# Scores for a row maximum: two row strips of TensorE, and two PSUM banks handled as one tile

### Which function is being tuned?

```python
scores = jnp.einsum('bhqd,bhkd->bhqk', Q, K) / scale
weights = jax.nn.softmax(scores, axis=-1)
attn = jnp.einsum('bhqk,bhkd->bhqd', weights, V)
```

### What was edited?

The scores for the maximum are computed from the high parts of q and k alone, over 32 rows instead of 96. Keys 0 to 511 of a unit's pair and keys 512 to 1023 become two strips: the first half of all keys lies in one strip of 32 partitions of a new tile `ka`, the second half in the next 32, and q's high part lies in both strips of a new tile `qa`; two heads share one such tile. The two matmuls of a unit read different strips and write the two banks of one tile `ps_a`. One semaphore says that both are full, one that both are free; one maximum covers 1024 elements, and one copy moves the row of 1024. Four further loads per head fill the strips. The scores of `ps_b` are computed as before.

```diff
+        ka = [t.sb(f"ka{i}", [P, TK // 2], F32R) for i in range(HU // 2)]
+        qa = [t.sb(f"qa{i}", [P, S], F32R) for i in range(HU // 2)]
-        mx = t.sb("mx", [P, NA, 2])
+        mx = t.sb("mx", [P, NA])
-        ps_a = [t.ps(f"ps_a{i}", [P, WA // 2]) for i in range(2)]
+        ps_a = t.ps("ps_a", [P, 2, WA // 2])
+        a_loaded = t.sems("a_loaded", HU)
+        A_LOADS = 4
+        def strip(u, i):
+            r = 64 * (u % 2) + HD * i
+            return slice(r, r + HD)
...
             def load(b, h, u):
+                for i in range(2):
+                    r = strip(u, i)
+                    half = kh[b, bass.ds(h * HD, HD), i * (KG // 2):(i + 1) * (KG // 2), :]
+                    sp.dma_start(ka[u // 2][r, :].rearrange("r (g t) -> r g t", t=G).bitcast(F32),
+                                 half.bitcast(F32)).then_inc(a_loaded[u], 16)
+                    sp.dma_start(qa[u // 2][r, :].rearrange("r (g t) -> r g t", t=G).bitcast(F32),
+                                 qh[b, bass.ds(h * HD, HD), :, :].bitcast(F32)).then_inc(a_loaded[u], 16)
...
                     if a == 0:
-                        pe.wait_ge(loaded[u], 16 * LOADS * j + 16 * LOADS)
+                        pe.wait_ge(a_loaded[u], 16 * A_LOADS * j + 16 * A_LOADS)
                     qt, kc = divmod(a, NKC)
+                    if not isinstance(at, int) or at > 0:
+                        pe.wait_ge(a_free, at)
                     for i in range(2):
-                        if not isinstance(at, int) or at > 0:
-                            pe.wait_ge(a_free[i], at)
-                        k = kc * WA + i * (WA // 2)
-                        pe.matmul(ps_a[i][:, :], qst[u][0:96, qt * P:(qt + 1) * P], kst[u][0:96, k:k + WA // 2],
-                                  start=True, stop=True).then_inc(a_full[i], 1)
+                        r, k = strip(u, i), kc * (WA // 2)
+                        mm = pe.matmul(ps_a[:, i, :], qa[u // 2][r, qt * P:(qt + 1) * P], ka[u // 2][r, k:k + WA // 2],
+                                       start=True, stop=True)
+                    mm.then_inc(a_full, 1)
...
+                    if s == 0:
+                        pe.wait_ge(loaded[u], 16 * LOADS * j + 16 * LOADS)
...
-                for i in range(2):
-                    act.wait_ge(a_full[i], (j * HU + u) * (NA + 1) + (NA + 1))
-                    act.copy(qst[u][96:97, i * HALF:(i + 1) * HALF], ps_a[i][0:1, :]).then_inc(a_free[i], 1)
+                act.wait_ge(a_full, (j * HU + u) * (NA + 1) + (NA + 1))
+                act.copy(qst[u][96:97, :], ps_a[0:1, :, :].rearrange("p i k -> p (i k)")).then_inc(a_free, 1)
...
-                    for i in range(2):
-                        dve.wait_ge(a_full[i], n * (NA + 1) + (a + 1))
-                        dve.tensor_reduce(mx[:, a, i:i + 1], ps_a[i][:, :], X, ALU.max).then_inc(a_free[i], 1)
+                    dve.wait_ge(a_full, n * (NA + 1) + (a + 1))
+                    dve.tensor_reduce(mx[:, a:a + 1], ps_a[:, :, :].rearrange("p i k -> p (i k)"), X, ALU.max).then_inc(a_free, 1)
```

More of the change, by code:

```diff
@@ L710, in attention @@
         preset, loaded = t.sem("preset"), t.sems("loaded", HU)
-        a_full, a_free, negm_done = t.sems("a_full", 2), t.sems("a_free", 2), t.sem("negm_done")
+        a_full, a_free, negm_done = t.sem("a_full"), t.sem("a_free"), t.sem("negm_done")
         b_full, exp_done, p_used = t.sems("b_full", 2), t.sems("exp_done", 2), t.sems("p_used", PR)
@@ L812, in unit @@
                             k = i * (NQ // 2) + q
-                            mm = pe.matmul(ps_a[i][0:1, q * P:(q + 1) * P], negm[:, k:k + 1], identb[:, :], start=True, stop=True)
-                        mm.then_inc(a_full[i], 1)
+                            mm = pe.matmul(ps_a[0:1, i, q * P:(q + 1) * P], negm[:, k:k + 1], identb[:, :], start=True, stop=True)
+                    mm.then_inc(a_full, 1)
                 else:
                     if a == 0:
-                        pe.wait_ge(loaded[u], 16 * LOADS * j + 16 * LOADS)
+                        pe.wait_ge(a_loaded[u], 16 * A_LOADS * j + 16 * A_LOADS)
                     qt, kc = divmod(a, NKC)
+                    if not isinstance(at, int) or at > 0:
+                        pe.wait_ge(a_free, at)
                     for i in range(2):
-                        if not isinstance(at, int) or at > 0:
-                            pe.wait_ge(a_free[i], at)
-                        k = kc * WA + i * (WA // 2)
-                        pe.matmul(ps_a[i][:, :], qst[u][0:96, qt * P:(qt + 1) * P], kst[u][0:96, k:k + WA // 2],
-                                  start=True, stop=True).then_inc(a_full[i], 1)
+                        r, k = strip(u, i), kc * (WA // 2)
+                        mm = pe.matmul(ps_a[:, i, :], qa[u // 2][r, qt * P:(qt + 1) * P], ka[u // 2][r, k:k + WA // 2],
+                                       start=True, stop=True)
+                    mm.then_inc(a_full, 1)
             def with_v(j, u, s):
@@ L839, in step @@
                 if s == 0:
-                    for i in range(2):
-                        pe.wait_ge(a_free[i], n * (NA + 1) + (NA + 1))
+                    pe.wait_ge(a_free, n * (NA + 1) + (NA + 1))
                 if s < NK:
@@ L924, in unit @@
                 if a < NA:
-                    for i in range(2):
-                        dve.wait_ge(a_full[i], n * (NA + 1) + (a + 1))
-                        dve.tensor_reduce(mx[:, a, i:i + 1], ps_a[i][:, :], X, ALU.max).then_inc(a_free[i], 1)
-                else:
-                    for i in range(2):
-                        dve.wait_ge(a_free[i], n * (NA + 1) + NA)
-                    dve.tensor_reduce(negm[:, :], mx[:, :, :].rearrange("p (q c) i -> p q (c i)", c=NKC), X, ALU.max,
+                    dve.wait_ge(a_full, n * (NA + 1) + (a + 1))
+                    dve.tensor_reduce(mx[:, a:a + 1], ps_a[:, :, :].rearrange("p i k -> p (i k)"), X, ALU.max).then_inc(a_free, 1)
+                else:
+                    dve.wait_ge(a_free, n * (NA + 1) + NA)
+                    dve.tensor_reduce(negm[:, :], mx[:, :].rearrange("p (q c) -> p q c", c=NKC), X, ALU.max,
                                       negate=True).then_inc(negm_done, 1)
```

### What did one profiled run look like?

How to read it: one execution, slowest core, us unless ns; L and a number is a source line. 1 busy time by engine, 2 the same in 40 slices (tenths; PEclk the granted TensorE clock), 3 DMA queues, 4 the chain that set the end, 5 groups by cost and what they waited for, 6 DMA issues and landing times. The chain is left out here.

```text
span 4557.5 us, 42321 instructions
## 1 busy us (share of the span) xinstructions
PE 3765.0 (83%) x13984; PEld 2085.9 (46%) x13984; DVE 2183.5 (48%) x3521; ACT 1343.4 (29%) x1566; POOL 1627.9 (36%) x1629
## 2 busy tenths in 40 slices
PE   7996799998889898499999687879954847659887
PEld 5775433333677333233333366633322524425554
DVE  3233565563454554565555356665533345343412
ACT  1011155554121355044454311125511112102121
POOL 1111000000000000178888567552126777777400
PEclk9998799999899899789999888989977567566766
DMA  5444422221323322443232254442126222222200
GB/s 162 127 132 122 116 42 42 42 42 56 120 86 108 70 56 49 126 88 85 67 81 68 87 165 127 145 100 67 42 100 172 56 74 64 58 76 58 59 0 9
DMA packets 358531, 381.37 MB, mean 84 GB/s; under 512 B 220001, under 2 KB 225217, under 8 KB 358161
## 3 DMA queue, kind: packets, MB, share of 16 engines
q1 hardware_dynamic: 285936, 224.70, 18.7%
q0 software_dynamic: 58656, 149.15, 11.7%
q10 hardware_dynamic: 13824, 6.17, 0.6%
HBM read 276.83 MB, written 103.06 MB: 83 GB/s over the span
## 5 line engine op out<-in xcount | busy, mean ns | idle before, releaser
L927 DVE TENSOR_REDUCE cross_mx<-cross_ps_a 128x1 f32<-128x512 f32 x1024 | 659.8, 686 | 424.0 <-PE cross_ps_a L823 420.0
L505 POOL DMA_INDIRECT out_rows<-table,out_idx x640 | 642.9, 1004 | 204.3 <-issue 194.8
L899 ACT ACTIVATE cross_p<-cross_ps_b 128x1024 f32<-128x1024 f32 x512 | 524.3, 1024 | 536.5 <-PE cross_ps_b L846 533.4
L833 PE MATMUL cross_ps_o<-cross_p,cross_v 128*33 128x512 f32 x2048 | 549.3, 615 | 0.3
L1375 POOL IOTA pos_pos_i<- 128x320 int32 x4 | 3.4, 862 | 1321.9 <-POOLq L86 1321.9
L823 PE MATMUL cross_ps_a<-cross_kst,cross_qst 96*128 96x512 f32 x1024 | 373.8, 443 | 89.9 <-DVE cross_oT L962 55.9
L927 DVE TENSOR_REDUCE self_mx<-self_ps_a 128x1 f32<-128x512 f32 x512 | 329.8, 686 | 221.3 <-PE self_ps_a L823 220.9
L846 PE MATMUL cross_ps_b<-cross_qst,cross_kst 97*128 97x512 f32 x1024 | 377.0, 450 | 4.8 <-PE cross_ps_o L833 4.8
L505 POOL DMA_INDIRECT cross_rows<-table,cross_idx x320 | 303.2, 948 | 109.8 <-issue 95.4
L846 PEld LDWEIGHTS cross_ps_b<-cross_qst,cross_kst 97*128 97x128 f32 x1024 | 156.0, 191 | 395.5 <-issue 392.7
L171 PE MATMUL moe_m<-moe_wh,moe_xh 128*128 128x512 f32 x640 | 265.2, 414 | 85.2 <-DVE moe_lo L1274 31.6
(11 more groups left out here) (344 smaller groups left out, 5361.2 us busy)
## 6 DMA issues: line engine op xcount, KB each, us to landing
moe_raw<-in_L_ffn_W_experts SPq DMA_DIRECT2D x32, 1024.0 KB
table<-ctx_kv POOLq DMA_DIRECT2D x32, 512.0 KB
cross_kst<-k_hi SPq DMA_DIRECT2D x64, 256.0 KB, 5.3
moe_raw<-in_L_ffn_W_qkv SPq DMA_DIRECT2D x12, 1024.0 KB
out_rows<-table,out_idx POOLq DMA_INDIRECT x640, 2.5
v<-ctx_vo POOLq DMA_DIRECT2D x8, 1056.0 KB
cross_v<-v SPq DMA_DIRECT2D x32, 264.0 KB, 6.5
ctx_x<-in_ctxT SPq DMA_DIRECT2D x8, 1024.0 KB
```

The costliest lines, as they stand in the source:

```text
L505: pool.indirect_dma_start(self.rows[u][:, s, :], None, self.table.rearrange("(n a) -> n a", a=1), bass.IndirectOffsetOnAxis(self.idx[u][:, ...
L833: mm = pe.matmul(ps_o[u % 2][64 * i:64 * i + V1, :], v[u][:, s, :], p[s % PR][:, i * HALF:(i + 1) * HALF], start=(s == 0), stop=(s == NK - ...
L899: act.activation(p[s % PR][:, :], ps_b[s % 2][:, :], ACT.Exp, scale=SCALE).then_inc(exp_done[s % 2], 1)
L927: dve.tensor_reduce(mx[:, a, i:i + 1], ps_a[i][:, :], X, ALU.max).then_inc(a_free[i], 1)
```

### What were the times without the change?

| | before |
|---|---|
| median of 3 runs | 4555.57 us |
| span of the profiled execution | 4557.5 us |
| TensorE matmul busy | 3765.0 us (83%) |
| VectorE busy | 2183.5 us (48%) |
| ScalarE busy | 1343.4 us (29%) |
| granted TensorE clock, mean | 0.850 |
| maxima over 512 (L927), cross and self | 659.8 and 329.8 us busy, 686 ns each |
| matmuls of `ps_a` (L823), cross and self | 373.8 and 192.4 us busy |
| 560 to 1100 us (steps of the first cross attention) | TensorE busy 535.72 of 540 us, clock 1.00 |
| 522 to 548 us (units alone, first cross attention) | TensorE busy 22.12 of 26 us, clock 0.50 |

### Faster or slower?

The edit cost 5.1% of the run time.

The change made the kernel slower: 4853.23 us, the median of 4 runs (4766.11 to 4901.79), against 4555.3 us before (4 runs, 4552.43 to 4560.4). The ratio is 1.0508, 95% interval 1.0458 to 1.0557; it rests on the two shorter runs, since runs over 1.5% above the shortest are left out of comparisons. The four runs took 4766.11, 4809.93, 4896.53 and 4901.79 us at mean granted TensorE clocks of 0.806, 0.798, 0.781 and 0.780: the lower the clock, the longer the run. The kernel before had 0.850. The profiled run is the shortest of the four, so what follows explains 206.6 us (span 4764.1 against 4557.5 us). Of the others only time and clock are known.

What follows compares the result with a forecast made beforehand. The prediction took the one tile's 2.03 us loop to bound a step, above TensorE's own 1.94 us. Its terms, -61 + 37 + 22 + 20 = +18 us, led to 4572 us, 8 times in 10 between 4475 and 4640.

Steps and rivals of the forecast that it cites:

- the sum: Whole kernel: -61 us in the steps, +37 ahead of the calls, +22 row copy, +20 VectorE's other work, giving +18 us.
- TensorE alone would need 1.94 us a step: Attention steps: with the score pair at about 0.39 us in place of 0.56, TensorE needs about 1.94 us, not 2.11.
- The pair itself: The two score matmuls for the maximum, side by side on two row strips: about 0.39 us in place of 0.56.
- the loop of the one tile takes 2.03 us and sets the step: Attention steps: weight loads, matmuls, maximum (about 1.22 us) and release (0.06 us) make a 2.03 us loop, more than 1.94.
- The strongest way to the other side: Steps: both strips load at once, loop closes in 1.94 us; 130 us saved against 70 lost, 4495 us; faster overall 0.37.
- The lost time ahead of the calls, 37 us: Ahead of the four attention calls: 60 units without other work take 2.2 us each in place of 1.58, losing 37 us.
- Row copy and heads' ends, 42 us lost: Row copy delays the next head's first unit 0.35 us, 22 us for 64 heads; VectorE's other work some 20 us.
- 61 us saved in the steps: Attention calls: each of 768 steps saves 0.08 us, 61 us in all.
- the 70 us lost on the other side: Whole kernel, in the strongest way to the other side: 70 us lost against 130 us saved over 768 steps.

### Why was the prediction wrong?

The prediction was 4572 us (4475 to 4640), a little slower; the kernel took 4853.23 us. It named the right direction, but by luck: most of what made the kernel slower is in none of its terms. The main cause of the measured slowdown is TensorE's clock: in the attention calls TensorE spends 530 us at 1.2 GHz in place of 63 us. Two parts of the change do this together. The maximum's matmuls use 32 rows of the array in place of 96, and the one tile makes TensorE wait 0.66 us at each head's end. In the profiled run the steps of the four calls took 1923.2 us against 1743.4 before, 179.8 us of the 206.6 us of difference. With 64 rows in each strip, and the waits, the one tile and the one semaphore each way as in the change, the steps took 1743.2 us and the kernel 4588.36 us. With the strips of 32 rows kept and two tiles again, so that the wait is gone, it took 4586.74 us. The kernel before took 4555.3 us, and the shortest run with the change 4766.11 us.

- **The step that failed: the sum took the clock inside the attention calls as given.** It counted the low clock only for the units ahead of each call, and valued the steps at the high clock. In the changed kernel's first cross attention the granted clock averages 0.78 (before 1.00), and a step at the low clock takes 3.73 us, at the high one 2.07 us.
- **What takes the clock.** It is not idle time alone: with 64 rows in each strip TensorE has the same 56 waits of 0.66 us, and the clock falls at none of them, while with 32 rows all 16 falls inside the calls follow such a wait. It is not the sharing of time by two matmuls: with both in one strip of 32 rows, one after the other, the kernel took 5093.15 us, at a clock of 0.78 in both cross calls. It is not the further loads either: the form with 64 rows has twice as many. It goes with the rows: one after the other over 96 rows 4660.6 us, over 65 rows 4738.01 us, with the same waits. The rows also decide how long it stays low: with 32 rows TensorE is busy for 49.85 of 50 us and the granted clock is 0.50. With one 97-row matmul of each step issued twice, the changed kernel took 4709.72 us at a clock of 0.99 in all four calls; but this also cut the wait from 0.66 to 0.43 us. The Trainium skill (TensorE: Matmul & The Clock Gate, Part 1) ties the gate to "how busy the PE has been recently". The runs here agree that waits matter, but not that a busy engine is enough: the records show it fully busy at the low level. What exactly is counted, and why 16 of the 56 waits cost the clock and the others do not, these runs leave open.
- **What the one tile adds to that.** It brings the waits. Without them, with strips of 32 rows and two tiles, the clock stays up in three of the four calls once it is up, and the kernel loses 32 us. With one tile and 96 rows the waits are there (0.85 us) and it loses 106 us, but the clock in the calls is 0.96 to 0.98. Both together lose 298 us by the medians, 211 us by the shortest run.
- **That TensorE alone would need 1.94 us a step.** Wrong: with strips and two tiles, where no maximum is waited for, it needed 2.08 us. The pair itself came near its forecast, 0.42 us for 0.39, and its two weight loads run together (0.18 us for both). But they begin only 0.66 us after the `ps_b` matmuls, so that these now hold the step for 0.66 us in place of 0.57. The trace before already showed the pause: the first weight load for v, whose matmuls run in pairs too, begins 0.325 us after the start of the last matmul ahead of it, and so does the strips' first load. The Trainium skill (TensorEngine Tiling (Array Packing), Tiling Modes) says that changing the tiling mode drains TensorE; the later start of the loads fits that.
- **That the loop of the one tile takes 2.03 us and sets the step.** Wrong in kind: units in close succession start 1.82 us apart (719.64, 721.46, 723.28 us), and with 96 rows the step stayed at 2.11 us. The forecast counted the second weight load one after the first. The step of 2.07 us came near 2.03 by chance: TensorE sets it. At the high clock this step saves 0.04 us, not 0.08. The strongest way to the other side, that both strips load at once and the loop closes in 1.94 us, came true in both of its conditions and still saved nothing, since TensorE needs 2.07 us.
- **The lost time ahead of the calls, 37 us.** Right in mechanism: units alone take 2.11 us in place of 1.58 (forecast 2.2), and the stretches ahead of the first exps grew by 28.6 us.
- **Row copy and heads' ends, 42 us lost, against 61 us saved in the steps.** With 64-row strips, where the clock is nearly as before, the medians of the intervals between exps show it by the place in the head: the two at a head's end grew by 0.32 us together, 20 us over 64 heads, and the others shrank by 0.45 us in a cross head and 0.18 us in a self head, also 20 us. So both terms were too large, and their errors cancel in part: that kernel ends 30 us above the one before it, and +18 was forecast. The two parts of the 42 us, row copy and other work of VectorE, were not measured apart.
- **Slips in the sums.** 4555.57 and 18 make 4574 and not 4572, and the 70 us lost on the other side are 79 by the prediction's own terms. Neither matters here.

### What carries over to other kernels?

Here a matmul over fewer rows was no shorter, and it cost the clock where TensorE also had short waits. Before packing small matmuls into strips, look at the granted clock around them, and afterwards compare a matmul that the change does not touch (here 615 against 708 ns). Filling the strip with more rows of useful terms cost the step nothing here (2.07 us with 32 and with 64 rows), while one more matmul a step cost 0.24 us. Merging two tiles into one brings waits where units follow each other closely, so try strips and merged tiles one at a time. Strips of 64 rows with two tiles were not run; the strips of 32 rows with two tiles save 20 us over all steps by the medians of their intervals, which their clock then takes away. And strips behind a matmul over nearly the full array start late, so the gain of running side by side can vanish (here 0.04 us a step is left).

### What did the hardware show that was not expected?

- TensorE stays at the low clock while its records leave no gap: 30.00 of 30 us and 49.85 of 50 us busy at 0.50, with 32-row strips.
- Waits of 0.66 us are followed by a fall of the clock with 32 rows (16 of 56) and not with 64 rows (none of 56).
- With one matmul more a step the kernel was faster: 4709.72 us against 4853.23 us, or 4766.11 us for the shortest run.
- The kernel's time scatters with the clock: 4766.11 to 4901.79 us at 0.806 to 0.780, where the 64-row form stays within 4587.02 to 4588.85 us. Why the clock differs from run to run is not shown.
- Two weight loads into different strips start 3 ns apart and take 0.18 us together; into one strip they start 108 ns apart (medians at the high clock). The Trainium skill (TensorE: Matmul & The Clock Gate, Part 3) says that a weight load overlaps running matmuls only when its row group differs. For the two strips the trace agrees: the second load begins 2 ns after the first strip's matmul. A strip behind the 97-row matmuls, whose rows take in the strip's, fits it too: its load comes 0.66 us in. The kernel before does not fit it: there the load over 96 rows begins 0.34 us in, 3 ns after the start of a 97-row matmul whose rows take in all of its own.
